# The router's logits as extra columns of the value and output products

## The diff under test

Before the change each block's normed row `x1` is turned by TensorE (c_x1T), copied by ScalarE, multiplied by `w_route` (c_logits), and then routed. After it, with `g` and `b` the gain and shift of the norm, `w_route * g` stands as 8 more columns beside the value weights (l_gain), and `w_out @ (w_route * g)` times a half as 8 more columns beside the output weights (l_turn, l_fold, once). The sum of both products is the logits' raw part; the mean times the column sums is taken off, the reciprocal deviation multiplied on, and `b @ w_route` is folded into `r_route`. Four small column loads at the start bring `g` and `b`. The expert's weights w_down are now loaded only after l_fold, whose turned weights use their space.

```diff
-    s.add(sp("w_down", k), 0.33, sp("zero", ZEROS - 1), begin=120.0 + 4 * k)
+    s.add(sp("w_down", k), 0.33, sp("zero", ZEROS - 1), dve("l_fold", 0), begin=120.0 + 4 * k)
+s.add(dve("l_gain", 0), 0.4, dve("z_fold", 0))
+s.line(0, [("pe", "l_turn", 0.45), ("act", "l_turn", 0.6), ("pe", "l_fold", 0.8), ("dve", "l_fold", 0.7)], dve("l_gain", 0))
...
-                   ("pe", "b_T", 0.23), ("act", "b_T", 0.39), ("pe", "b_v", 0.92), ("act", "b_v", 0.65)], act("mix", b, 0))
+                   ("pe", "b_T", 0.23), ("act", "b_T", 0.39), ("pe", "b_v", 0.97), ("act", "b_v", 0.85)], act("mix", b, 0))
...
-                   ("act", "c_gate", 0.6), ("dve", "c_gate", 0.5), ("pe", "c_out", 0.87), ("dve", "c_out", 0.52), ("dve", "c_stat", 0.95),
-                   ("pool", "c_rstd", 0.62), ("dve", "c_norm", 1.1), ("pe", "c_x1T", 0.23), ("act", "c_x1T", 0.39),
-                   ("pe", "c_logits", 0.47), ("dve", "c_route", 1.3), ("pe", "c_place", 0.4), ("dve", "c_place", 0.45),
-                   ("pool", "c_scatter", 1.05)], act("mix", b, 1))
+                   ("act", "c_gate", 0.6), ("dve", "c_gate", 0.5), ("pe", "c_out", 0.87), ("dve", "c_out", 0.7), ("dve", "c_stat", 0.95),
+                   ("pool", "c_rstd", 0.62), ("dve", "c_norm", 1.1)], act("mix", b, 1))
+s.line(b, [("dve", "c_route", 1.5), ("pe", "c_place", 0.4), ("dve", "c_place", 0.55), ("pool", "c_scatter", 1.05)], pool("c_rstd", b))
+s.wait(pool("c_scatter", b), dve("c_norm", b))
+s.wait(pe("c_out", b), dve("l_fold", 0))
...
-            s.wait(act("a_T", b), pe("c_logits", u))
+            s.wait(act("a_T", b), dve("c_gate", u))
...
-        w_vz = sb("w_vz", [P, C, D + H])
+        w_vz = sb("w_vz", [P, C, D + H + E])
-        w_out = sb("w_out", [P, C, D])
+        w_out = sb("w_out", [P, C, D + E])
...
 elif name == "b_v":                                # TensorE
-    s.end(project(m[:, 0:D + H], xT[u], w_vz))
+    s.after("dve", "l_gain", 0)
+    s.end(project(m[:, 0:D + H + E], xT[u], w_vz))
 elif name == "c_out":
     s.after("dve", "c_gate", b)
-    s.end(project(m[:, 0:D], qT[u], w_out))
-elif name == "c_x1T":
-    s.after("dve", "c_norm", b)
-    s.end(transposes(m, halves(x1[u][:, 0:D])))
-elif name == "c_logits":
-    s.after("act", "c_x1T", b)
-    s.end(project(m[:, 0:E], oT[u], w_route))
+    s.after("dve", "l_fold", 0)
+    s.end(project(m[:, 0:D + E], qT[u], w_out))
+elif name == "l_turn":
+    s.loaded(weights0, W0_ALL)
+    s.end(transposes(m, [w_out[:, c, k * P:(k + 1) * P] for k in range(C) for c in range(C)]))
+elif name == "l_fold":
+    for c in range(C):
+        for k in range(C):
+            pe.matmul(m[:, c * E:(c + 1) * E], w2_all[:, (k * C + c) * P:(k * C + c + 1) * P], w_vz[:, k, D + H:], start=(k == 0), stop=(k == C - 1))
+    for k in range(C):
+        pe.matmul(m[:, 2 * E:3 * E], ones[:, :], w_vz[:, k, D + H:], start=(k == 0), stop=(k == C - 1))
+    for k in range(C):
+        ins = pe.matmul(m[:, 3 * E:4 * E], col_b[:, k:k + 1].broadcast_to([P, P]), w_route[:, k, :], start=(k == 0), stop=(k == C - 1))
+    s.end(ins)
...
 elif name == "b_v":                                # ScalarE
     act.activation(zt[u][:, :], m[:, D:D + H], ACT.Tanh, scale=0.5)
+    act.copy(raw[u], m[:, D + H:D + H + E])
     s.end(values(vaug[u], m))
...
 elif name == "c_out":                              # VectorE
     m = filled("c_out", b)
+    s.after("act", "b_v", b)
+    own.mark(dve.tensor_tensor(raw[u], m[:, D:D + E], raw[u], ALU.add))
+    own.join()
     s.end(dve.scalar_tensor_tensor(out=tmp[u], in0=m[:, 0:D], scalar=0.5, in1=xn[u], op0=ALU.mult, op1=ALU.add))
...
 elif name == "c_route":
-    own.mark(dve.tensor_tensor(logits[k][:, :], m[:, 0:E], r_route[:, :], ALU.add))
+    own.mark(dve.scalar_tensor_tensor(out=raw[u], in0=minus_csum[:, :], scalar=mv[u][:, 0:1], in1=raw[u], op0=ALU.mult, op1=ALU.add))
+    own.join()
+    own.mark(dve.scalar_tensor_tensor(out=logits[k][:, :], in0=raw[u], scalar=rstd[u][:, 0:1], in1=r_route[:, :], op0=ALU.mult, op1=ALU.add))
     own.join()
...
 load_cols(sp, col_gate, t["r_gate"], cols_in)
+load_cols(sp, col_g, t["r_n1"][0:D], cols_in)
+load_cols(sp, col_b, t["r_n1"][D:2 * D], cols_in)
 load_w(sp, w_q[:, :, :], "w_q", weights_q)
```

More of the change, by code:

```diff
@@ L163, in all_steps @@
                    ("dve", "b_res", 0.45), ("dve", "b_stat", 0.95), ("pool", "b_rstd", 0.62), ("dve", "b_norm", 0.47),
-                   ("pe", "b_T", 0.23), ("act", "b_T", 0.39), ("pe", "b_v", 0.92), ("act", "b_v", 0.65)], act("mix", b, 0))
+                   ("pe", "b_T", 0.23), ("act", "b_T", 0.39), ("pe", "b_v", 0.97), ("act", "b_v", 0.85)], act("mix", b, 0))
         s.wait(dve("b_res", b), pool("a_bias", b))
-        s.wait(pe("b_v", b), dve("z_fold", 0))
+        s.wait(pe("b_v", b), dve("z_fold", 0), dve("l_gain", 0))
         s.add(pool("b_bias", b), 0.8, dve("b_norm", b), sp("rows", 0))
@@ L435, in build @@
         r_route = sb("r_route", [P, E])
+        minus_csum = sb("minus_csum", [P, E])
+        col_g, col_b = (sb(f"col_{n}", [P, C]) for n in ("gain", "shift"))
         rope = sb("rope", [P, 2, D])
@@ L466, in build @@
         w_adapt = [w_qk2[:, 0, :], w_qk2[:, 1, :], w_vz[:, :, :].rearrange("p c n -> p (c n)")[:, 0:2 * D],
-                   w_out[:, :, :].rearrange("p c n -> p (c n)")]
+                   w_out[:, :, :].rearrange("p c n -> p (c n)")[:, 0:2 * D]]
         ARENA = 3 * D + ROW + 2 * 2 * D + VROW
@@ L514, in build @@
         zt = columns("zt", SLOTS, H)
+        raw = columns("raw", SLOTS, E)
         all_own = arenas[:, :, :].rearrange("p u n -> p (u n)")
@@ L826, in step @@
                     s.after("dve", "c_place", b)
+                    s.after("dve", "c_norm", b)
                     s.after("dve", "c_sum", b)
@@ L1005, in step @@
                         pe.wait_ge(weights_o, 32)
-                        pe.wait_ge(cols_in, 16 * 6)
+                        pe.wait_ge(cols_in, 16 * 10)
                     else:
@@ L1049, in step @@
                     s.after("dve", "c_gate", b)
-                    s.end(project(m[:, 0:D], qT[u], w_out))
-                elif name == "c_x1T":
-                    s.after("dve", "c_norm", b)
-                    s.end(transposes(m, halves(x1[u][:, 0:D])))
-                elif name == "c_logits":
-                    s.after("act", "c_x1T", b)
-                    s.end(project(m[:, 0:E], oT[u], w_route))
+                    s.after("dve", "l_fold", 0)
+                    s.end(project(m[:, 0:D + E], qT[u], w_out))
[3 more added lines that the diff above has]
+                elif name == "l_fold":
+                    s.after("act", "l_turn", 0)
+                    s.after("dve", "l_gain", 0)
+                    for c in range(C):
[6 more added lines that the diff above has]
+                    s.end(ins)
                 elif name == "c_place":
@@ L1178, in step @@
                     m = filled("a_T", b)
-                    s.after("pe", "c_logits", b - SLOTS)
+                    s.after("dve", "c_gate", b - SLOTS)
                     s.end(act.copy(xT[u], m[:, 0:D]))
@@ L1184, in step @@
                     s.end(act.copy(xT[u], m[:, 0:D]))
-                elif name in ("b_oT", "b_T", "c_oT", "c_x1T", "e_oT", "e_T"):
+                elif name in ("b_oT", "b_T", "c_oT", "e_oT", "e_T"):
                     m = filled(name, b)
@@ L1203, in step @@
                     s.end(ins)
+                elif name == "l_turn":
+                    m = filled("l_turn", b)
+                    s.end(act.copy(w2_all[:, 0:2 * D], m))
                 elif name == "c_sum":
@@ L1354, in step @@
                     s.end(dve.scalar_tensor_tensor(out=qT[u], in0=qT[u], scalar=1.0, in1=oT[u], op0=ALU.add, op1=ALU.mult))
+                elif name == "l_gain":
+                    for c in range(C):
+                        ins = dve.tensor_scalar(w_vz[:, c, D + H:], w_route[:, c, :], col_g[:, c:c + 1], None, ALU.mult)
+                    s.end(ins)
+                elif name == "l_fold":
+                    m = filled("l_fold", b)
+                    own.mark(dve.tensor_scalar(w_out[:, :, D:], m[:, 0:2 * E].rearrange("p (c e) -> p c e", c=C), 0.5, None, ALU.mult))
+                    own.mark(dve.tensor_scalar(minus_csum[:, :], m[:, 2 * E:3 * E], -1.0, None, ALU.mult))
+                    own.join()
+                    s.end(dve.tensor_tensor(r_route[:, :], m[:, 3 * E:4 * E], r_route[:, :], ALU.add))
                 elif name == "c_out":
                     m = filled("c_out", b)
+                    s.after("act", "b_v", b)
+                    own.mark(dve.tensor_tensor(raw[u], m[:, D:D + E], raw[u], ALU.add))
+                    own.join()
                     s.end(dve.scalar_tensor_tensor(out=tmp[u], in0=m[:, 0:D], scalar=0.5, in1=xn[u], op0=ALU.mult, op1=ALU.add))
@@ L1370, in step @@
                     n, k = PLACE[b], PLACE[b] % 2
-                    m = filled("c_logits", b)
```

(10 more changed lines are left out.)

## What the kernel has to compute

```python
gate = sigmoid(out @ gate_w + gate_b)
attn = out * gate @ out_w
x = _ln(src + attn, n1_g, n1_b)            # (x - m) / sqrt(v + eps) * g + b
logits = xr @ moe_gate_w + moe_gate_b      # xr: the rows of x, 8 experts
top_v, top_i = top_k(logits, 2)
wts = softmax(top_v)
chosen = max(top_i, axis=-1)
```

## Where the time went without the edit

| | before |
|---|---|
| median of 3 runs | 688.61 us (687.42 to 692.84) |
| the profiled execution | 685.89 us, span 684.2 us |
| TensorE busy | 618.1 us, 90% |
| TensorE weight load busy | 471.3 us, 69% |
| VectorE busy | 444.7 us, 65% |
| ScalarE busy | 370.3 us, 54% |
| GpSimd busy | 267.7 us, 39% |
| granted TensorE clock, mean | 0.968 |
| the chain that ended last | TensorE 72%, ScalarE 10%, VectorE 5%, GpSimd 4%, DMA 4% |

### Its profile

How to read it: one execution, slowest core, us unless ns; L and a number is a source line. 1 busy time by engine, 2 the same in 40 slices (tenths; PEclk the granted TensorE clock), 3 DMA queues, 4 the chain that set the end, 5 groups by cost and what they waited for, 6 DMA issues and landing times.

```text
span 684.2 us, 20065 instructions
## 1 busy us (share of the span) xinstructions
PE 618.1 (90%) x7944; PEld 471.3 (69%) x7944; DVE 444.7 (65%) x1309; ACT 370.3 (54%) x835; POOL 267.7 (39%) x646
## 2 busy tenths in 40 slices
PE   3999999999899999999978899999937899989996
PEld 3877777888778777788856566665824566766664
DVE  2636665578873555556888588666758766888543
ACT  1655545655446555565521667677762556665443
POOL 5243232222240222211231475666458855443322
PEclk9999999999999999999988999999977799999998
DMA  7998954651210200000115747454031111010000
GB/s 195 316 298 289 305 184 155 199 159 20 70 57 17 73 17 10 17 25 2 43 47 159 231 138 199 132 155 120 29 109 33 34 32 50 27 55 3 17 18 31
DMA packets 63316, 69.60 MB, mean 102 GB/s; under 512 B 10480, under 2 KB 55160, under 8 KB 63224
## 3 DMA queue, kind: packets, MB, share of 16 engines
q1 hardware_dynamic: 60728, 63.81, 30.3%
q0 software_dynamic: 1536, 4.33, 2.0%
q10 hardware_dynamic: 960, 0.20, 0.1%
HBM read 40.83 MB, written 30.47 MB: 104 GB/s over the span
## 4 chain that ended last, share of the span: by engine, by line
PE 72%; ACT 10%; DVE 5%; POOL 4%; issue 4%; DMA 4%; ACTq 1%; POOLq 0%; SPq 0%; DVEq 0%
PE ps L889 18%; PE ps L881 9%; PE ps L896 9%; PE ps L958 8%; PE ps L939 7%; PE ps L971 7%; PE ps L1093 5%; ACT pts L1157 5%; PE ps L1083 4%; PE ps L917 3%; PE ps L954 2%; ACT arenas L1226 2%; DMA x_keep<-arenas 1%; DMA arenas<-in_x 1%; DVE negmax L1304 1%
## 5 line engine op out<-in xcount | busy, mean ns | idle before, releaser
L1304 DVE TENSOR_REDUCE negmax<-ps 128x16 f32<-128x2048 f32 x48 | 109.9, 2290 | 63.9 <-PE ps L939 63.9
L1157 ACT ACTIVATE pts<-ps 128x1024 f32<-128x1024 f32 x96 | 93.1, 1022 | 69.5 <-PE ps L958 69.2
L881 PE MATMUL ps<-ident,arenas 128*128 128x128 f32 x452 | 74.7, 280 | 17.4 <-ACT arenas L1246 11.8
L881 PEld LDWEIGHTS ps<-ident,arenas 128*128 128x128 f32 x452 | 53.7, 143 | 35.6 <-ACT arenas L1246 12.2
L784 POOL TENSOR_TENSOR rstd<-mv,minus_half 128x1 f32<-128x1 f32 x64 | 37.0, 578 | 84.9 <-DVE mv L1270 84.5
L800 POOL CAST parts<-negmax 128x16 bf16<-128x16 f32 x48 | 10.2, 212 | 140.2 <-DVE negmax L1304 140.2
L1093 PE MATMUL ps<-w,arenas 128*128 x176 | 42.8, 387 | 4.0 <-ACT arenas L1226 3.5
L958 PE MATMUL ps<-arenas 32*128 32x128 f32 x960 | 44.4, 302 | 0.0
L954 PE MATMUL ps<-maxT,sel 32*128 32x128 bf16 x768 | 44.3, 218 | 0.0
L1093 PEld LDWEIGHTS ps<-w,arenas 128*128 128x128 f32 x176 | 32.0, 190 | 15.5 <-issue 11.9
L1083 PE MATMUL ps<-w,arenas 128*128 x88 | 41.3, 596 | 0.4 <-DVE arenas L1453 0.2
(11 more groups left out here) (330 smaller groups left out, 1518.6 us busy)
## 6 DMA issues: line engine op xcount, KB each, us to landing
sorted_x<-zeros SPq DMA_DIRECT2D x29, 528.0 KB, 5.9
arenas<-table SPq DMA_DIRECT2D x22, 388.5 KB, 3.3
w<-in_w SPq DMA_DIRECT2D x16, 512.0 KB, 4.9
arenas<-sorted_x SPq DMA_DIRECT2D x22, 132.0 KB, 2.5
sorted_x<-arenas SPq DMA_DIRECT2D x22, 128.0 KB, 2.4
c_in<-in_ctx SPq DMA_DIRECT2D x16, 128.0 KB, 2.9
table<-in_b SPq DMA_DIRECT2D x1, 2048.0 KB
pts<-cT_keep SPq DMA_DIRECT2D x16, 128.0 KB, 2.7
```

What stands on the lines that cost most here:

```text
L881: last = pe.transpose(dst[:, n * P:(n + 1) * P], x, ident[:, :])
L1157: ins = act.activation(pts[n % 2][:, k * 8 * P:(k + 1) * 8 * P].rearrange("p (a k) -> p a k", a=2), x_all4[:, 2 * k:2 * k + 2, :], ACT.Exp ...
L1304: s.end(dve.tensor_reduce(negmax[n % 2][:, :, :], x_all4.rearrange("p r (g k) -> p r g k", g=4), AX.X, ALU.max, negate=True))
```

## Expected

The prediction took TensorE as the limit and summed -10.7 (relief) + 0.9 (columns) + 2 (fold) + 0.5 (loads) - 0.5 (last block's shorter chain to the scatter) = -7.8 us, to about 681 us, range 673 to 690.

## On the chip

New time over old: 1.0078, so slower.

The changed kernel takes 692.11 us (median of 9 runs, 690.17 to 694.72), the kernel before 688.41 us (9 runs, 684.86 to 692.84): a ratio of 1.0078, 95% interval 1.005 to 1.0106. It is slower by 3.7 us in the medians and by 5.4 us by the ratio, and 681 us was forecast.

What follows compares the result with a forecast made beforehand.

Steps and rivals of the forecast that it cites:

- The relief: Per block of rows, two transposes and the w_route product leave TensorE: 0.67 us each block, 10.7 us less over 16 blocks.
- VectorE's two operations: Two small added VectorE operations of about 0.2 us per block, mostly in idle time, with no term in the sum.
- That TensorE is the limit where the change acts: In two stretches said to hold most router work, TensorE is busy 95.28 and 98.31 of 100 us and sets the time.
- The added columns: Eight more columns in each of two products per block: 0.03 us per product, 0.9 us more in all.
- The fold: Four transposes and eight tiny products on TensorE, done once: about 2 us more.
- The four column loads: Loads at 0.60 us of issue each put later loads back 2.4 us; charged at 0.5 us.
- That TensorE begins on other data: At the start TensorE works on other data, so the loads' 2.4 us delay was charged at only 0.5 us.
- The rival named in the prediction: New order delays ready work or scores wait for VectorE; TensorE idles over 10 us more, 692 us; slower by over 1%: 0.12.
- some us: The engines' orders, planned anew over the whole kernel, may give or take some us; no term in the sum.

## Looking back

### Why the prediction was wrong

**The main cause** of the slowdown is that TensorE, freed of work, sits idle where the last blocks are routed, and its clock falls there. From 340 to 370 us it was busy 18.5 of 30 us instead of 24.4, and its waits from 340 to 372 us came to 11.5 us instead of 6.0, with VectorE's part 10.5 instead of 1.3. The granted clock fell from 0.83 to 0.66, and a product with w_kv set there took nearly twice as long (2.08 us instead of 1.13 for the same product with the clock held). From 340 to 400 us 27.6 us lay at half clock instead of 10.2. The products of the third attention that used to fill that stretch came later: of w_kv's 128 matmuls 33 were begun by 370 us before, and 13 after. The stretch from where the last block's rows have their places among the experts' tiles (the last place) to the first gather of the third attention, in which the change alters only the order, grew by 5.8 us. With only the clock held, by 67 matmuls that nobody reads, the changed kernel ran in 685.11 us, 0.9982 of the kernel before instead of 1.0078: 6.6 us came back. An estimate for the share of the 17.4 us at half clock that the change added is 17.4 / 27.6 of these, 4.2 us.

**The new order has the larger part in this.** The relief and VectorE's two operations, in the order of before and without fold and column loads, ran at 0.9965 of the kernel before; the changed kernel without fold and column loads, so with nearly the same work in the new order, ran at 1.0059. That is 6.5 us, of which the 16 added columns are 0.9 us; the two intervals end at 0.9997 and begin at 1.0. The longest single wait, 3.2 us for VectorE's count of all blocks, stands in every kernel with the new order (but where filler hides it) and in none with the old, since the new plan gave the last block's place product the PSUM bank of that count. What this one wait costs was not tried alone. In the old order, with the relief and the two operations, the profiled clock of the stretch was 0.66 as well, and there was no loss.

The Trainium skill, TensorE: Matmul & The Clock Gate, in its Terms, puts the penalty at the throttled time times one minus the clock's share, so half of it. By that rule an estimate for the 27.6 us that holding the clock took away is 13.8 us; the 6.6 us given back lie well below it. That part of the throttled time is spent waiting for VectorE anyway would explain this, but isn't shown.

**That TensorE is the limit where the change acts** was read from two averages, busy 95.28 and 98.31 of 100 us. That was the step that failed. The two averages were said to hold most of the router's work, but from 200 to 300 us no block is routed. Eight of the sixteen are routed from 150 to 200 us, where TensorE was busy 45.8 of 50 us, three from 300 to 340 and five from 340 to 370 us. There TensorE was busy 24.4 of 30 us and VectorE 25.5, having waited for TensorE only 1.4 us. The trace of the kernel before shows that stretch, and it wasn't in the sum.

**The relief, counted at 10.7 us off the span,** is the term that failed. The router's turn and product taken out of the old order, with nothing added, brought 3.6 us (0.9948 of the kernel before), and its last block was placed 6.2 us earlier. In the changed kernel 4.2 us were won between the first output product and the last place, and 7.8 us with the clock held (from 5.0 us behind to 2.8 us ahead of the kernel before). The forecast for this, less the added columns, was 9.8 us. So more of the work that leaves TensorE leaves the span while the clock holds; the 7.8 us also hold what the new order does there.

**The added columns.** The forecast of 0.03 us for each product fits: a single value matmul grew from 392 to 399 ns, an output one from 379 to 386 ns, with four of each per block and 16 blocks that is 0.9 us.

**The fold, forecast at 2 us,** cost about that. The way from the first value product to the first output product takes 70.6 us with it and 68.5 us without it in the same order, 2.1 us. How it is placed matters: in the order of before the first output product came at 141.6 us with the fold at about 120 us of the plan, and at 137.6 us with the fold at 42 us.

**The four column loads, forecast at 0.5 us,** cost 1.9 us at the first value product; issued later, 1.5 us of it were back, though the total (1.0062 instead of 1.0078) doesn't tell them from nothing. That TensorE begins on other data was wrong: its first big product stood at 14.7 instead of 12.9 us.

**VectorE's two operations, taken as free,** (its busy time grew by 7.7 us, 0.48 us per block) cost 4.4 us when they alone were put into the kernel before (1.0064). The time at half clock from 340 to 400 us rose there from 10.2 to 16.8 us; that the clock is the reason isn't shown. Taken out of the changed kernel they gave nothing (1.0075), and its wait of 3.2 us for the count stayed. A cost in one order is not its cost in another.

**The rival named in the prediction** was that the new order would raise TensorE's idle time by over 10 us and end at 692 us. That is what came: the span less TensorE's busy time grew from 66.1 to 77.6 us. Its road was another one in part: of the growth 5.9 us lie from 340 to 370 us, where the last blocks are routed, and 3.0 us from 200 to 300 us. The forecast put the new order at "some us" either way and at nothing in the sum. The plan's own estimate, worked out by the kernel's source from its step costs without any clock, had gone from 673.2 to 677.0 us. The old order with all the work and a badly set fold was as slow as the changed kernel (1.0079), and with an early fold and late loads it came to 1.0033, with an interval that meets the changed kernel's. With the clock held, 22 of w_kv's matmuls are begun by 370 us, not 33, and the way from the last place to the first gather is still 2.2 us longer than before. How much of the whole kernel's loss is the order and how much the fold stays open.

### What to carry to other kernels

Before time taken off TensorE is counted, look at the very stretch where it leaves. Here another engine was busy 25.5 of 30 us there and hardly waited, the freed time became idle time, and with it the clock fell and the remaining products grew dearer. Watch the granted clock stretch by stretch, before and after, and what other work the engine has there. Where a scheduler plans the order anew, compare its own estimate first, and look for new waits such as a shared PSUM bank. If the clock has fallen in a stretch, a cheap test is to add matmuls that nobody reads: what comes back is what the low clock costs there. Do the same to the kernel before, or the loss between the two isn't split.

### What the runs showed of the hardware

The idle matmuls made a kernel faster: 67 of them, bf16 with 512 columns (12 took 2.75 us, so 0.23 us each), raised the granted clock from 340 to 370 us from 0.66 to 1.00 and saved 6.6 us.

The spread between runs of one kernel goes with the same clock. Of 25 executions of the kernel before one had a mean granted clock of 0.976 and took 683.07 us, another 0.954 and took 692.80 us. The changed kernel's nine had 0.952 to 0.962 and took 690.17 to 694.72 us; the 19 of 82 executions of the kernel before with a clock of 0.962 or less took 688.35 to 694.24 us. So at like clocks the two kernels hardly differ, and the change looks less like a fixed cost of 5 us than like one that makes the low-clock course of the kernel the usual one.
